# Softmax denominators of a cross-attention: GpSimd adds the probabilities of five pairs of key blocks

### What is the reference?

```python
# layer 0, called with img_fea = ctx_1024, aud_fea = layernorm(x); layer 1 alike
query, key, value = (aud_fea, img_fea, img_fea)
attn = jnp.einsum('bhnd,bhmd->bhnm', q, k) * scale
attn = jax.nn.softmax(attn, axis=-1)
x = jnp.einsum('bhnm,bhmd->bhnd', attn, v)
# layer 1: the same softmax attention over the context, then @ proj_w.T + proj_b
```

### What does the change do?

GpSimd adds the probabilities of blocks (1,2), (3,4), (5,6), (7,8) and (9,10) of each unit into `acc`, in two instructions of two heads each, and TensorE runs one group of ones matmuls on `acc` for a pair where it ran two on `probs`. `acc` is one buffer, so a pair's addition waits for the ones group of the pair before. A slot of `probs` is free when its values are weighed and, for a paired block, when GpSimd has added it. GpSimd's normalisation of the unit before stands after the first pair of a unit and ahead of its second. The fours of rough scores have listed places in place of even ones; a place is 3 times the phase plus 0 (values), 1 (scores) or 2 (end).

```diff
--- before.py
+++ after.py
@@ -1158,6 +1158,22 @@
         place = g.xnT[:, :, :].rearrange("p k t -> p (k t)")
         o_norm = place[:, HPC * GROUP:(HPC + HALVES) * GROUP].rearrange("p (h q) -> p h q", q=GROUP)
         den, rden = (place[:, (HPC + HALVES + i) * GROUP:(HPC + HALVES + i + 1) * GROUP] for i in range(2))
+        acc = place[:, 0:HPC * GROUP].rearrange("p (h q) -> p h q", q=GROUP)
+        PAIR_STARTS = (1, 3, 5, 7, 9)
+        pooled = sem("pooled")
+
+        def adds_upto(b, k):
+
+            return b * (NK - len(PAIR_STARTS)) + k + 1 - sum(start <= k for start in PAIR_STARTS)
+
+        def pairs_upto(b, k):
+
+            return b * len(PAIR_STARTS) + sum(start < k for start in PAIR_STARTS)
+
+        def is_paired(k):
+
+            return any(start <= k <= start + 1 for start in PAIR_STARTS)
+
         keys_cleared, copied, taken = sem("keys_cleared"), sem("copied"), sem("taken")
         cleared, filled, freed, top_step, top_ready = (
             sem("cleared"), sem("filled"), sem("freed"), sem("top_step"), sem("top_ready"))
@@ -1179,7 +1195,7 @@
 
         slots = {(v, k): {"values": [], "scores": [], "end": []} for v in range(NU + 2) for k in range(NK)}
         PLACES = ("values", "scores", "end")
-        FIRST_FOUR, LAST_FOUR, ROWS_AT = -1, 3 * (NK - 2), 3 * (NK - 1)
+        FOURS_AT, ROWS_AT = (-3, -1, 1, 4, 6, 8, 11, 13, 17, 19, 22, 24, 26, 28, 30, 32), 35
 
         def add_items(v, place, items):
             at = divmod(v * NK * len(PLACES) + place, len(PLACES))
@@ -1195,7 +1211,7 @@
                 fours = [[("chunk", v, pair, qt, c) for pair in range(2)] for qt in range(QT) for c in range(CHUNKS)]
 
                 for i, four in enumerate(fours):
-                    add_items(v, FIRST_FOUR + i * (LAST_FOUR - FIRST_FOUR) // (len(fours) - 1), four)
+                    add_items(v, FOURS_AT[i], four)
                 add_items(v, ROWS_AT, [("rows", v, pair) for pair in range(2)])
             if v >= 2 and (proj_t is None or v == NU + 1):
                 slots[v, END["out"]]["scores"].append(("turn",) if proj_t is None else ("project",))
@@ -1344,10 +1360,15 @@
             def add_up(b, k):
 
                 rows, slot = rows_of(k, S), (b * NK + k) % PROBS
+                if k in PAIR_STARTS:
+                    return
                 if k == 0 and b >= 1:
                     pe.wait_ge(den_kept, b)
+                if is_paired(k):
+                    pe.wait_ge(pooled, 2 * pairs_upto(b, k))
                 for h in range(HPC):
-                    mm = pe.matmul(den_bank[h * HD:(h + 1) * HD, 0:GROUP], ones[0:rows, :], probs[0:rows, slot, h, :],
+                    mm = pe.matmul(den_bank[h * HD:(h + 1) * HD, 0:GROUP], ones[0:rows, :],
+                                   acc[:, h, :] if is_paired(k) else probs[0:rows, slot, h, :],
                                    start=(k == 0), stop=(k == NK - 1))
                 mm.then_inc(added, 1)
 
@@ -1390,7 +1411,7 @@
                 act.copy(o_norm[:, b % HALVES, :], o_bank[:, 0:GROUP]).then_inc(o_kept, 1)
 
             def keep_den(b):
-                act.wait_ge(added, (b + 1) * NK)
+                act.wait_ge(added, adds_upto(b, NK - 1))
 
                 if b >= 1:
                     act.wait_ge(rden_ready, b * len(END["rden"]))
@@ -1411,7 +1432,12 @@
                         n = at * SCORES + i
                         act.wait_ge(scored, n + 1)
                         if i == 0 and at >= PROBS:
-                            act.wait_ge(added, at - PROBS + 1)
+                            old = divmod(at - PROBS, NK)
+                            act.wait_ge(weighed, at - PROBS + 1)
+                            if is_paired(old[1]):
+                                act.wait_ge(pooled, 2 * pairs_upto(old[0], old[1] + (old[1] in PAIR_STARTS)))
+                            else:
+                                act.wait_ge(added, adds_upto(*old))
                         act.activation(probs[0:rows, at % PROBS, i * TOGETHER:(i + 1) * TOGETHER, :].rearrange("p h q -> p (h q)"),
                                        score_place(n)[0:rows, :], ACT.Exp).then_inc(exped, 1)
                     if k == LAG - 1 and b >= 1:
@@ -1513,11 +1539,24 @@
             if proj_t is not None:
                 pool.tensor_tensor(x[:, :, :], x[:, :, :], proj_b[:, :].rearrange("p (o c) -> p o c", o=1)
                                    .to_broadcast([P, x.shape[1], C]), ALU.add).then_inc(x_biased, 1)
+            def add_pair(b, start):
+                first, second = ((b * NK + k) % PROBS for k in (start, start + 1))
+                pool.wait_ge(exped, (b * NK + start + 2) * SCORES)
+                if (b, start) != (0, PAIR_STARTS[0]):
+                    before = pairs_upto(b, start) - 1
+                    pool.wait_ge(added, adds_upto(before // len(PAIR_STARTS), PAIR_STARTS[before % len(PAIR_STARTS)] + 1))
+                for half in range(2):
+                    heads = slice(half * HPC // 2, (half + 1) * HPC // 2)
+                    pool.tensor_tensor(acc[:, heads, :], probs[:, first, heads, :], probs[:, second, heads, :], ALU.add
+                                       ).then_inc(pooled, 1)
+
             for b in range(NU):
-                if b >= 1:
-                    normalise(b - 1)
-                if spare_pool is not None and b == NU - 1:
-                    spare_pool(pool)
+                for start in PAIR_STARTS:
+                    add_pair(b, start)
+                    if start == PAIR_STARTS[0] and b >= 1:
+                        normalise(b - 1)
+                    if start == PAIR_STARTS[0] and spare_pool is not None and b == NU - 1:
+                        spare_pool(pool)
             normalise(NU - 1)
 
 
```

### What does the profiler show before the change?

How to read it: one execution, slowest core, us unless ns; L and a number is a source line. 1 busy time by engine, 2 the same in 40 slices (tenths; PEclk the granted TensorE clock), 3 DMA queues, 4 the chain that set the end, 5 groups by cost and what they waited for, 6 DMA issues and landing times. The chain is left out here.

```text
span 1472.9 us, 19978 instructions; the slowest of 8 cores (1465.4 to 1472.9 us)
## 1 busy us (share of the span) xinstructions
PE 1193.9 (81%) x7504; PEld 488.2 (33%) x7504; DVE 1103.0 (75%) x1435; ACT 823.2 (56%) x1425; POOL 540.3 (37%) x318
## 2 busy tenths in 40 slices
PE   5789798789696793699999999992599999993594
PEld 2322142132141260122222122211467777771132
DVE  5889999999989868777777776846865765553783
ACT  4587677677656343365555655661167655551352
POOL 1989989989999703000000000012400000003001
PEclk9778779798675695699999999995799999996696
DMA  6254354354463248000000000000010200006000
GB/s 165 73 128 115 87 129 119 97 125 114 97 159 103 74 116 165 0 1 1 1 1 1 1 1 1 1 1 19 12 55 23 75 6 8 9 5 157 11 2 7
DMA packets 51977, 83.40 MB, mean 57 GB/s; under 512 B 10552, under 2 KB 31690, under 8 KB 51882
## 3 DMA queue, kind: packets, MB, share of 16 engines
q1 hardware_dynamic: 49786, 82.13, 22.7%
q10 hardware_dynamic: 2096, 0.01, 0.1%
HBM read 60.19 MB, written 6.20 MB: 45 GB/s over the span
## 5 line engine op out<-in xcount | busy, mean ns | idle before, releaser
L1415 ACT ACTIVATE xa_att_probs<-psum 128x512 f32<-128x512 f32 (+1 forms) x468 | 256.2, 595 | 194.4 <-PE psum L1328 194.3
L787 DVE TENSOR_TENSOR_SCAN ssm_h<-psum,ssm_state,ssm_dbx 128x512 f32<-128x512 f32 x256 | 307.4, 1262 | 26.2 <-ACT psum L668 8.6
L555 POOL TENSOR_TENSOR ssm_dbx<-ssm_u,ssm_rows 128x1024 f32<-128x1024 f32 x128 | 299.2, 2360 | 16.9 <-DVE ssm_h L787 11.2
L1464 DVE TENSOR_REDUCE xa_att_tops<-psum 128x2 f32<-128x802 f32 (+1 forms) x240 | 225.0, 984 | 96.8 <-PE psum L1285 96.2
L905 PE MATMUL psum<-ssm_h,ssm_sum_states 128*64 128x512 f32 x512 | 186.5, 800 | 74.1 <-DVE ssm_h L796 66.6
L668 ACT ACTIVATE psum<-ssm_delta,ssm_a_neg 128x512 f32<-128x512 f32 x256 | 172.2, 686 | 87.7 <-DVE ssm_h L787 86.9
L1505 POOL TENSOR_TENSOR xnT<-xnT 128x512 f32<-128x512 f32 (+1 forms) x10 | 11.7, 1166 | 482.2 <-DVE xnT L1495 482.2
L1328 PE MATMUL psum<-xa_qs,xa_ks 128*128 128x512 f16 (+2 forms) x520 | 150.9, 372 | 10.3 <-DVE xa_att_tops L1464 5.7
L1350 PE MATMUL psum<-xa_att_probs,xa_att_ones 128*32 128x512 f32 (+3 forms) x1040 | 127.9, 564 | 2.7 <-ACT xnT L1397 2.7
L563 POOL TENSOR_TENSOR ssm_h<-ssm_h,ssm_rows 128x1024 f32<-128x1024 f32 (+1 forms) x64 | 120.5, 1883 | 4.9 <-ACT ssm_state L681 4.9
L1340 PE MATMUL psum<-xa_att_probs,xa_v 128*32 128x512 f32 (+1 forms) x832 | 111.6, 609 | 0.0
(11 more groups left out here) (277 smaller groups left out, 1811.4 us busy)
## 6 DMA issues: line engine op xcount, KB each, us to landing
ssm_rows<-ssm_bc_rows SPq DMA_DIRECT2D x128, 256.0 KB, 4.4
ssm_delta<-early SPq DMA_DIRECT2D x28, 256.0 KB, 4.2
ssm_u<-early SPq DMA_DIRECT2D x28, 256.0 KB, 6.0
xa_qs<-xa_q_scratch SPq DMA_DIRECT2D x12, 256.0 KB, 11.4
xa_ks<-xa_k_scratch SPq DMA_DIRECT2D x3, 800.5 KB
xa_ks<-context_keys_scratch SPq DMA_DIRECT2D x3, 800.5 KB, 11.1
X<-in_x SPq DMA_DIRECT2D x4, 512.0 KB, 11.3
early<-in_ctx_t SPq DMA_DIRECT2D x2, 800.5 KB, 7.0
```

The costliest lines, as they stand in the source:

```text
L555: pool.tensor_tensor(dbx[:, s % 2, i:i + 2, :], u[:, half, i:i + 2, :], rows[:, s % ROWS, 0:1, :].to_broadcast([P, 2, W]), ALU.mult).then_ ...
L787: dve.tensor_tensor_scan(h[:, s % HS, i, :], da_bank[(s * ND + i) % DA][:, :], dbx[:, s % 2, i, :], state[:, at:at + 1], ALU.mult, ALU.add ...
L1415: act.activation(probs[0:rows, at % PROBS, i * TOGETHER:(i + 1) * TOGETHER, :].rearrange("p h q -> p (h q)"), score_place(n)[0:rows, :], A ...
L1464: dve.tensor_reduce(tops[:, pair, qt, :, c], out[:, :, 0:width], AX_X, ALU.max).then_inc(freed, 1)
```

### How fast was the old version?

| what | value |
|---|---|
| median of two timed runs | 1519.38 us (1484.08 and 1554.69) |
| the profiled execution's own time | 1474.73 us |
| span of the slowest core (core 7) | 1472.9 us |
| spans of the eight cores | 1465.4 to 1472.9 us |
| PE, DVE, ACT, POOL busy over the span | 81%, 75%, 56%, 37% |
| stretch 805 to 860 us (inside the cross-attention of layer 0): PE, DVE, ACT, POOL busy | 52.79, 41.02, 32.88, 1.28 of 55 us |
| granted TensorE clock in that stretch | 1.00 |

### What was predicted before the run?

The prediction took TensorE to bound the first cross-attention: -21 us for saved ones groups, +60 for stalls and +27 for the clock gave +66 us over about 1479, so 1545 us, range 1512 to 1570.

### What happened to the run time?

Change in run time: +6.3%.

The changed kernel takes 1587.18 us in the median of 11 runs (1567.33 to 1648.14), the kernel before 1484.60 us in the median of 10. The ratio is 1.063, with a 95% interval of 1.058 to 1.069. The medians contain some disturbed executions, the ratio does not. The profiled execution's span went from 1472.9 to 1566.9 us, by 94.0 us.

What follows compares the result with a forecast made beforehand.

Steps and rivals of the forecast that it cites:

- TensorE bounds layer 0's cross-attention and runs in order: First cross-attention: TensorE is busy about 53 of every 55 us at full clock, its instructions in one fixed order.
- The ones groups saved are worth 2.7 us a unit, 21 us in all: First cross-attention: five of thirteen ones groups go, about 0.5 us gained for each, some 21 us over eight units.
- The stall is 9.3 us in each of six units: TensorE at pair (3,4): its sum waits behind GpSimd's normalisation, which waits for VectorE's last reciprocals; 9.3 us, six units.
- The escape that the prediction named: VectorE's last reciprocal comes earlier and the clock stays up: stalls of 2 or 3 us, kernel about 1475 us.
- 4.5 us in the last unit: Last unit of the first cross-attention: with VectorE free, TensorE's stall is about 4.5 us; all stalls together 60 us.
- The clock costs 4 to 5 us after each stall, 27 us: After each 9 us stall TensorE runs about 11 us at half clock, losing 4 to 5 us; six times, about 27 us.
- By throughput the additions fit: GpSimd's addition of a pair, two instructions of 2.36 us, 4.8 us, fits between two ones groups of pairs.
- Nothing in layer 1: In the second, smaller cross-attention the change is worth about nothing.

### Why was the prediction wrong: the right main cause, and a sum too small by 27 us?

The forecast was 1545 us, +66 us, with a range to 1570; measured were a ratio of 1.063, about +93 us on a base of 1480, and a median of 1587.18 us. The main cause was named beforehand: GpSimd works in order, and the normalisation of the unit before stood ahead of pair (3,4), while TensorE needed that pair's sum before VectorE's last reciprocal had released the normalisation. With only that order changed, the normalisation after the third pair, the ratio fell from 1.063 to 1.011: 5.2 of the 6.3 points, and a unit of 61.5 us fell to 50.2 us (49.6 before the change). A unit is the work for 512 queries and four heads; there are eight in layer 0. Part of what the order costs is the pair's own addition behind the normalisation: with the order kept and the additions cut to 8 of 512 queries a unit took 52.4 us, with both edits 46.0.

Step by step:

- **TensorE bounds layer 0's cross-attention and runs in order.** Right. It was busy 288.3 of the 300 us from 620 to 920; after the change 241.2 of 300, and the unit became longer by 11.9 us.
- **The ones groups saved are worth 2.7 us a unit, 21 us in all, not 5 us a unit, since scores meet running exponentials.** Somewhat low. With the normalisation moved and the additions cut to 8 of 512 queries a unit took 46.0 us, a saving of 3.6 us, or 29 us over eight units. The wait on exponentials was real: in the changed kernel two score matmuls with nothing between them and the pair before waited and took 0.88 us instead of 0.60.

```profile
855.08 0.88 PE L1344 MATMUL psum<-xa_qs,xa_ks 128*128 128x512 f16 x2 [0.19 <-ACT xa_att_probs L1441]
```

- **The stall is 9.3 us in each of six units.** Right: 8.77 us in the trace. Half of it, 4.5 us, is the wait for the reciprocals and the normalisation, as the kernel with the order kept and the additions cut showed; the rest is the addition of the pair behind them. The escape that the prediction named, VectorE reaching its last reciprocal earlier and stalls of only 2 or 3 us, did not happen: GpSimd waited 11.46 us for the reciprocal.
- **4.5 us in the last unit.** Wrong, it was 15.7 us. The step has no price for the spare work that GpSimd does there between the normalisation and the next addition: a power for the next stage and a reduction over all partitions. The trace of the kernel before already showed the reduction with 5.89 us of issue ahead of it, that is time in which GpSimd waited for nothing that the profile shows; no addition stood behind it there, and the step left both sides out. In the changed kernel GpSimd changed its configuration at 1041.2 us and the reduction ran at 1046.65; it changed it again at 1047.0, and the next addition began at 1054.61.

These are the reduction before the change, then the configuration changes after it and the addition behind them, from the timeline of GpSimd and the view of the instructions of its two lines:

```profile
973.28 0.38 POOL L1620 PARTITION_ALL_REDUCE early<-early  x1 [5.89 <-issue]
...
L1659 POOLq MODIFY_POOL_CONFIG  x2: 4/4/4, 1041.2 to 1041.2; - x2
L1550 POOLq MODIFY_POOL_CONFIG  x2: 83/83/83, 1047.0 to 1047.0; - x2
...
1054.61 4.64 POOL L1550 TENSOR_TENSOR xnT<-xa_att_probs 128x1024 f32<-128x1024 f32 x2 [7.58 <-issue]
```

Loading code twice fits these rows, but no run tried it. The Trainium skill, GPSIMD Engine Reference, section Instruction dispatch, says that the first call to a freshly loaded kernel pays a load of about 6 us that no instruction of the profile shows; the 5.4 us ahead of the reduction are close to it, the 7.6 us behind it are more. Moving the spare work behind the last pair won nothing (ratio 1.012 against 1.011), since VectorE then waited 33.84 us for it ahead of its last reciprocals.

- **The clock costs 4 to 5 us after each stall, 27 us.** Right in kind, too large. The granted clock fell from 1.00 to 0.50 (2.4 to 1.2 GHz) 4.6 us after TensorE went quiet and rose at 878.8 us, 6 us after it started again; I had taken the 12 us seen at the start of the stage, where TensorE came from a longer quiet. With matmuls of zeros through the stall the granted clock stayed at 1.00 there and a unit was 2.5 us shorter (59.0 us, in one execution), so six stalls cost about 15 us in clock.
- **By throughput the additions fit.** True and not enough; this is the step that failed, since it put the additions' effect on the other engines at nothing. GpSimd kept up with TensorE: with the normalisation moved no pair in the middle units was waited for. But the units that prepare a next one ended with an addition beside VectorE's two small instructions on the maxima, which took 1.02 and 2.27 us instead of 0.18 and 0.19. TensorE waited 2.5 us for their result and fell to half clock again. Without the addition of pair (9,10) both took 0.2 us, and the unit fell from 50.2 to 46.6 us although TensorE had a ones group more. Between full and cut additions the price is 4.2 us a unit, some 30 us over the seven units that prepare a next one.

The operands fit which instructions were hit, though no run changed them. Beside an addition, VectorE's reductions from PSUM kept their 0.95 us and its reciprocals their 0.94 us, as in the kernel with the normalisation moved:

```profile
825.60 4.68 POOL L1550 TENSOR_TENSOR xnT<-xa_att_probs 128x1024 f32<-128x1024 f32 x2 [3.54 <-PE psum L1370]
826.26 0.94 DVE L1521 RECIPROCAL xnT<-xnT 128x128 f32<-128x128 f32 x1
827.81 1.89 DVE L1490 TENSOR_REDUCE xa_att_tops<-psum 128x2 f32<-128x802 f32 x2 [0.60 <-PE psum L1301]
```

The one that took 2.27 us reads two tensors in SBUF, as GpSimd's addition does. Each of the two ended just behind an addition: in the changed kernel GpSimd's two additions of pair (9,10) ended at 892.02 and 894.33 us, VectorE's two instructions at 892.07 and 894.38. The Trainium skill, SBUF — State Buffer, section Who interferes with whom, says that a VectorE instruction with two SBUF inputs contends with a GpSimd instruction that reads SBUF. It also says that `tensor_scalar` can contend when its operands meet the conditions of a two-port mode, and that in such a mode the one that issues first blocks the other for its whole length. The trace agrees by these ends; that the `tensor_scalar` ran in such a mode is not shown.

- **Nothing in layer 1.** Wrong by about 7 us: from the last normalisation of layer 0 to the end of the span it was 472.7 us and is 480.1 us; with the additions cut to 8 queries and the order kept it was 472.9 us. TensorE's waits for pairs there are 75.7 - 69.6 = 6.1 us; in its second unit the two additions of a pair took 3.6 to 4.2 us instead of 2.5, beside VectorE's preparation of the next weights in SBUF.

The sum with the measured terms: -29 (saving) + 68 (six times 61.5 - 50.2, stall and clock) + 30 (additions beside the maxima) + 16 (last unit) + 7 (layer 1) = 92 us, against 94.0 us between the two profiled spans. The terms come from different kernels and may overlap a little, so that the sum comes so close is partly luck. The failed step is the price of the additions: I counted them as time on GpSimd alone. The two terms left out or too small, 30 us at the ends of units and 11 us in the last unit, exceed the whole miss of 27 us; the saving and the clock had erred the other way, by 8 and 12 us.

### What carries over to other kernels?

Work given to an idle engine inherits that engine's program order: before placing it, write down what each of its neighbours in that order waits for, and put it ahead of anything released later than its own consumer needs it. One move of the normalisation took the ratio from 1.063 to 1.011.

A share of busy time says whether the work fits, not what it meets. Look for short instructions of VectorE with operands in SBUF on the way of the bounding engine, and keep GpSimd's long additions away from them: with the normalisation moved, leaving out one pair of five turned a unit from 50.2 to 46.6 us.

A wait removed in the middle of a stage may stand at its end, as that of the spare work did: ask who waits for the moved work as well.

### What did the runs show of the hardware that I had not expected?

- A 128x1024 addition of GpSimd held VectorE's 128x8 instruction with two SBUF inputs for 2.27 us instead of 0.19, and its 128x8 `tensor_scalar` from SBUF took 1.02 us instead of 0.18; reciprocals (0.94 us) and reductions from PSUM beside it were not longer. With the normalisation moved, twelve 128x256 `tensor_scalar` instructions from SBUF in the last unit took 8.29 us in all, beside two additions of 5.02 us, where in the changed kernel they took 3.96 us before the additions began.
- TensorE's clock fell to half in stalls of 8.8 and of 4.5 us, but also at a unit's end, where the waits were 2.5 and 0.6 us with little work around them. In the changed kernel the granted clock from 620 to 920 us was 0.86 on the slowest core; with four pairs and the normalisation moved it was 1.00.
- The reduction over partitions, busy for 0.38 us, kept GpSimd from other work for about 13 us: from 1041.2 to 1054.6 us.
